# Splitting an output scaling between two engines, moving a gate-row load, and re-timing routing and expert tiles in a fused attention and mixture-of-experts kernel

### What does this kernel compute?

```python
xn = layernorm(x)
Q, K, V = xn @ Wq.T + bq, xn @ Wk.T + bk, xn @ Wv.T + bv
attn = softmax(Q @ K.T / 32) @ V
chosen = argmax(xn @ gate_w.T)            # one of 8 experts for each row
ffn = xn + xn @ expert_w[chosen].T        # top-1 expert
out = x + attn + ffn
```

### What was edited?

The second output tile of a block (`stag[:, D:2*D]`) is scaled by VectorE, under a semaphore of its own, and the first by ScalarE as before. ScalarE's wait for V and for the stored normalized rows, and its three loads of gate rows into `G2`, stand after the 16th eviction of the query stage and no longer ahead of the evictions of `Mt`. The routing pieces run at steps 90 + (0, 3, 4, 5, 6, 7, 8, 11) for 90 + (0, 2, 3, 4, 5, 6, 7, 9), TensorE's two products for them one and two steps later, the first gathers two steps later. Expert tiles begin at step 106 for 104, and follow each other after 27/8 = 3.375 steps for 29/8 = 3.625. The statistics of group 4 come after the first V tile; the subtraction on `G1` and `pass1(0)` come after the last V tile.

```diff
@@ -22,16 +22,16 @@
 NP = 16 * NB
 LEAD = 20
 NX = 39
-C0 = 104
+C0 = 106
 R0 = 90
-ROUTE_AT = {R0 + s: k for k, s in enumerate((0, 2, 3, 4, 5, 6, 7, 9))}
+ROUTE_AT = {R0 + s: k for k, s in enumerate((0, 3, 4, 5, 6, 7, 8, 11))}
 PRE = 8
 G0 = -LEAD
 
 
 def half(n):
 
-    return 2 * C0 + 1 + 29 * n // 4
+    return 2 * C0 + 1 + 27 * n // 4
 
 
 def units_before(c):
@@ -55,7 +55,7 @@
 LAST = max(NP, half(NX - 1) // 2 + 6)
 
 GROUPS = [(i,) for i in range(4)] + [(i, i + 1) for i in range(4, NT, 2)]
-STAT_AFTER = {2: 5, 3: 6, 4: 7}
+STAT_AFTER = {0: 4, 2: 5, 3: 6, 4: 7}
 STAT_AFTER.update({i: i // 2 + 5 for i in range(6, NT - 6, 2)})
 
 
@@ -271,6 +271,7 @@
         t_l = sem("t_l")
         v_l = sem("v_l")
         a_O = sem("a_O")
+        v_O = sem("v_O")
         st_out = sem("st_out")
         cw = sem("cw")
         ld_rc = sem("ld_rc")
@@ -464,7 +465,7 @@
 
             def add_out(b, q):
                 i = 2 * b + q
-                g.wait_ge(a_O, i + 1)
+                g.wait_ge(v_O if q else a_O, b + 1)
                 g.wait_ge(st_base[i % 3], 16 * (i // 3 + 1))
                 g.dma_start(out_h[i * 128:(i + 1) * 128, :], stag[:, q * D:(q + 1) * D],
                             accum_op=Alu.add).then_inc(st_out, 16)
@@ -505,7 +506,7 @@
                 n = (c + 18) // 3
                 if c % 3 == 0 and 0 <= n < 32:
                     cast_w(n)
-                if c == R0 + 10:
+                if c == R0 + 12:
                     g.wait_ge(v_perm, 1)
                     for p in range(4):
                         g.wait_ge(st_xnb[p], 16 * 8)
@@ -595,7 +596,6 @@
                 v.wait_ge(t_tp, i + 1)
                 v.tensor_copy(xnT[:, i * D:(i + 1) * D], (pMb, pEb)[i % 2][:]
                               ).then_inc(v_xnT, 1)
-            stat(4)
             v.wait_ge(ld_bv, 16)
             pV = [pO[0], pO[1], pS]
             for i in range(NT):
@@ -617,15 +617,11 @@
                          logit[:, 8 * i + 41:8 * i + 42])
                     v.drain()
                     v.sem_inc(v_x, 1)
-                if i == 29:
-                    v.wait_ge(ld_g1, 48)
-                    for k in range(2):
-                        v.tensor_tensor(G1[:, k * D:(k + 1) * D], G1[:, k * D:(k + 1) * D],
-                                        G1[:, 2 * D:3 * D], op=Alu.subtract)
-                if i == 30:
-                    pass1(0)
-
-            for i in range(1, NT):
+            v.wait_ge(ld_g1, 48)
+            for k in range(2):
+                v.tensor_tensor(G1[:, k * D:(k + 1) * D], G1[:, k * D:(k + 1) * D],
+                                G1[:, 2 * D:3 * D], op=Alu.subtract)
+            for i in range(NT):
                 pass1(i)
             v.wait_ge(a_cq, 1)
 
@@ -807,6 +803,14 @@
                     sub(SUB_AT[c])
                 if c + LEAD < NP:
                     runmax(c + LEAD)
+                if c % 16 == 15 and 0 <= c < NP - 1:
+                    b = c // 16
+                    v.drain()
+                    v.wait_ge(t_PV, c + 1)
+                    if b >= 1:
+                        v.wait_ge(st_out, 32 * b)
+                    v.tensor_scalar(stag[:, D:2 * D], pO[1][:], linv[:, 1:2], None,
+                                    op0=Alu.mult).then_inc(v_O, 1)
                 if (c + 4) % 16 == 0 and 0 <= (c + 4) // 16 < NB:
                     rowmax((c + 4) // 16)
                 if first:
@@ -886,13 +890,6 @@
             a.copy(ub[:], pM[:, 48:56]).then_inc(a_u, 1)
 
             pX = [pO[0], pO[1], pS]
-
-            a.wait_ge(v_V, NT)
-            for p in range(4):
-                a.wait_ge(st_xnb[p], 16 * 8)
-            for k in range(3):
-                a.dma_start(G2[:, k * D:(k + 1) * D],
-                            gw_h[:, (4 + k) * D:(5 + k) * D]).then_inc(ld_g2, 16)
             for c in range(8):
                 a.wait_ge(t_M, c + 1)
                 a.copy(Mt[:, c * D:(c + 1) * D], pX[c % 3][:]).then_inc(a_M, 1)
@@ -925,6 +922,14 @@
                         :, gq % 2, :, j, :]
                 a.activation(dst, bank[k % 6].rearrange("p (a q) -> p a q", a=2),
                              Act.Identity, bias=vb[:, j:j + 1], scale=1.0).then_inc(a_Q, 1)
+                if k == 15:
+
+                    a.wait_ge(v_V, NT)
+                    for p in range(4):
+                        a.wait_ge(st_xnb[p], 16 * 8)
+                    for r in range(3):
+                        a.dma_start(G2[:, r * D:(r + 1) * D],
+                                    gw_h[:, (4 + r) * D:(5 + r) * D]).then_inc(ld_g2, 16)
                 if j == 7 and gq >= 1:
                     a.wait_ge(a_Q, k + 1)
                     for h in range(2):
@@ -963,9 +968,8 @@
                     a.wait_ge(t_PV, c + 1)
                     if b >= 1:
                         a.wait_ge(st_out, 32 * b)
-                    for q in range(2):
-                        a.activation(stag[:, q * D:(q + 1) * D], pO[q][:], Act.Copy,
-                                     bias=0.0, scale=linv[:, q:q + 1]).then_inc(a_O, 1)
+                    a.activation(stag[:, 0:D], pO[0][:], Act.Copy,
+                                 bias=0.0, scale=linv[:, 0:1]).then_inc(a_O, 1)
                 evict_job(2 * c)
                 j = c + LEAD
                 if j < NP:
@@ -1111,7 +1115,7 @@
                 if k % 2 == 0:
                     t.wait_ge(a_P, c // 2 + 1)
                 if k == 0:
-                    t.wait_ge(a_O, 2 * b - 1) if b else t.wait_ge(a_Q, 64)
+                    t.wait_ge(a_O, b) if b else t.wait_ge(a_Q, 64)
                 if c == NP - 1:
                     for q in range(2):
                         for kt in range(2):
@@ -1125,7 +1129,7 @@
                 for kt in range(2):
                     for q in range(2):
                         if k + kt == 0 and q == 1 and b:
-                            t.wait_ge(a_O, 2 * b)
+                            t.wait_ge(v_O, b)
                         for h in range(2):
                             mm = t.matmul(pO[q][:, h * 512:(h + 1) * 512], ptile(c, kt, q),
                                           V3[:, 2 * k + kt, h * 512:(h + 1) * 512],
@@ -1191,12 +1195,12 @@
                         tr = t.transpose(pM[:, 256 + q * 128:256 + (q + 1) * 128],
                                          mx[:, q:q + 1].to_broadcast([128, 128]), ident[:])
                     tr.then_inc(t_mB, 1)
-                if c == R0 + 1:
+                if c == R0 + 2:
                     t.wait_ge(v_oh, 1)
                     t.matmul(pE[:, 0:256], tri[:, 128:256], ohr[:], start=True, stop=True)
                     t.matmul(pE[:, 256:512], tri[:, 0:128], ohr[:],
                              start=True, stop=True).then_inc(t_cnt, 1)
-                if c == R0 + 8:
+                if c == R0 + 10:
                     t.wait_ge(v_inv, 2)
                     for i in range(NT):
                         mm = t.matmul(pE[:, 0:78], Ar[:, i * 128:(i + 1) * 128],
```

### Where does the old version spend its time?

The page is one execution under the profiler, slowest core; times in us unless marked ns, Lnnn a source line. Parts: engine busy times, 40 slices in busy tenths (PEclk is TensorE's granted clock), DMA queues, the critical chain, the costliest instruction groups (busy, mean ns, idle before and its releaser), DMA issues.

```text
span 1428.6 us, 24923 instructions; the slowest of 8 cores (1411.3 to 1428.6 us)
## 1 busy us (share of the span) xinstructions
PE 1354.7 (95%) x9042; PEld 835.0 (58%) x9042; DVE 772.6 (54%) x1115; ACT 566.5 (40%) x740; POOL 564.8 (40%) x517
## 2 busy tenths in 40 slices
PE   5999589999999999999979999999999999999997
PEld 2455244447666665666646666666666666666653
DVE  4886378875888988889572323232323232322230
ACT  3666023444444444444233434343434343434341
POOL 1012000000445545454245455555464555464564
PEclk9999879999999999999999999999999999999999
DMA  9999954763568987775115776877666868687875
GB/s 224 276 243 215 145 170 152 218 197 123 129 162 148 177 162 163 165 161 142 42 31 164 179 209 170 212 194 205 188 191 182 218 173 207 196 182 193 196 195 142
DMA packets 58903, 251.49 MB, mean 176 GB/s; under 512 B 7616, under 2 KB 8000, under 8 KB 48256
## 3 DMA queue, kind: packets, MB, share of 16 engines
q0 software_dynamic: 28768, 151.27, 48.1%
q1 hardware_dynamic: 25552, 82.38, 18.7%
q10 hardware_dynamic: 4464, 16.25, 3.6%
HBM read 203.22 MB, written 87.29 MB: 203 GB/s over the span
## 4 chain that ended last, share of the span: by engine, by line
PE 74%; DMA 11%; DVE 5%; issue 3%; ACT 2%; DVEq 2%; POOL 2%; ACTq 0%; SPq 0%; POOLq 0%
PE pO L1130 24%; PE pS L1105 23%; PE pE L1147 8%; PE pO L1089 5%; PE pO L1017 4%; DMA s_xnb<-xnb 3%; DMA out<-px 3%; PE pS L1089 2%; DMA We<-s_W,widx 2%; DVE dump L577 2%; PE pS L1017 2%; PE pO L1061 1%; PE pE L1139 1%; ACT stag L967 1%; DVEq L664 1%
## 5 line engine op out<-in xcount | busy, mean ns | idle before, releaser
L1130 PE MATMUL pO<-V,ring 128*128 128x512 bf16 x2040 | 487.2, 382 | 6.1 <-ACT stag L967 5.9
L1105 PE MATMUL pS<-Qb,xnT 128*128 128x256 bf16 x4096 | 488.3, 273 | 3.7 <-DVE run L665 2.6
L1105 PEld LDWEIGHTS pS<-Qb,xnT 128*128 128x128 bf16 x4096 | 399.7, 98 | 99.7 <-issue 7.9
L665 DVE TENSOR_TENSOR run<-run,pS 128x512 f32<-128x512 f32 x240 | 165.0, 688 | 455.9 <-ACT ring L978 433.9
L978 ACT COPY ring<-pS 128x512 f32<-128x512 f32 x256 | 149.7, 585 | 478.1 <-PE pS L1105 459.2
L1130 PEld LDWEIGHTS pO<-V,ring 128*128 128x128 bf16 x2040 | 199.0, 98 | 208.4 <-issue 17.6
L577 DVE SCALAR_TENSOR_TENSOR dump<-px,nmean,G 128x1024 uint8<-128x1024 f32 x192 | 263.7, 1373 | 28.9 <-DMA px<-x 8.4
L447 POOL TENSOR_TENSOR acc<-acc,ring 128x512 f32<-128x512 f32 x112 | 156.1, 1394 | 200.5 <-ACT ring L990 199.5
L450 POOL TENSOR_TENSOR acc<-acc,ring 128x512 f32<-128x512 f32 x112 | 153.1, 1367 | 16.1
L687 DVE TENSOR_TENSOR ring<-ring,pM 128x1024 f32<-128x1024 f32 x128 | 154.6, 1212 | 4.5 <-PE pM L1191 3.2
L1147 PE MATMUL pE<-We,xgT 128*128 128x512 bf16 x624 | 148.1, 380 | 7.6 <-DMA We<-s_W,widx 7.5
(11 more groups left out here) (131 smaller groups left out, 836.8 us busy)
## 6 DMA issues: line engine op xcount, KB each, us to landing
px<-x SPq DMA_DIRECT2D x64, 512.0 KB, 4.5
xin<-x SPq DMA_DIRECT2D x32, 512.0 KB, 7.8
s_W<-ewp POOLq DMA_DIRECT2D x32, 512.0 KB, 9.1
out<-px SPq DMA_DIRECT2D x32, 512.0 KB, 6.1
out<-stag POOLq DMA_DIRECT2D x30, 512.0 KB, 9.7
s_xnb<-xnb SPq DMA_DIRECT2D x32, 256.0 KB, 8.1
s_Q<-Qst ACTq DMA_DIRECT2D x14, 512.0 KB, 5.5
Qb<-s_Q ACTq DMA_DIRECT2D x14, 512.0 KB
```

Source lines behind the costliest of these rows:

```text
L665: v.tensor_tensor(run[:], run[:], ps, op=Alu.max).then_inc(v_max, 1)
L1105: mm = t.matmul(pS[:, o:o + 256], xnT4[:, 2 * k + kt, dc, :], Qb4[:, b % 2, dc, :], start=(dc == 0), stop=(dc == 7))
L1130: mm = t.matmul(pO[q][:, h * 512:(h + 1) * 512], ptile(c, kt, q), V3[:, 2 * k + kt, h * 512:(h + 1) * 512], start=(k + kt == 0), stop=(k = ...
```

### How long did it take before?

| | before |
|---|---|
| time, median of 3 runs | 1427.07 us |
| time of the profiled execution | 1429.98 us |
| its span (slowest core) | 1428.6 us |
| spans of the 8 cores | 1411.3 to 1428.6 us |
| mean granted TensorE clock of the cores | 0.978 to 0.988 |
| TensorE matmul busy | 1354.7 us (95%) |
| VectorE busy | 772.6 us (54%) |
| ScalarE busy | 566.5 us (40%) |
| GpSimd busy | 564.8 us (40%) |

### What did the forecast say?

TensorE, busy for 95% of the span, was taken as the bound, so gains come mostly from its waits: 9.4 + 7 + 4 + 3 = 23 us, 1427 - 23 = 1404 us, 8 times in 10 between 1393 and 1418.

### Did it help?

Slower: a run takes 2.2% more time than it did.

| | before | after |
|---|---|---|
| time, median of the 3 comparable runs | 1427.07 us (1426.97 to 1427.72) | 1459.39 us (1456.52 to 1460.66) |
| ratio after / before | | 1.0221, 95% interval 1.0197 to 1.0246 |
| time of the profiled execution | 1429.98 us | 1460.66 us |
| its span | 1428.6 us | 1459.3 us |
| TensorE matmul busy | 1354.7 us | 1355.3 us |

The kernel became slower by 2.2%. The two TensorE times are of different cores and can't be compared as they stand, because the trace of the one has 9042 matmul records and that of the other 8905. On core 1, with 9042 records both times, the time rose from 1352.2 to 1360.5 us.

The account below looks back on a forecast made before the run.

Parts of the forecast that it names:

- The scaling on VectorE: Block ends: scaling the two output tiles in parallel saves about 4 of the 5.9 us TensorE waited for ScalarE.
- The gate-row load: Ahead of Mt: the 19.6 us wait goes, about 10 us become a new wait, the loop begins about 9.4 us earlier.
- Routing: TensorE's routing waits of 6.1 and 3.2 us: one more step of room each gives back about 7 of 9.3 us.
- Expert tiles: Expert tiles end 7 steps earlier, before the scores run out: about 3 of 7.5 us of waits for We go.
- The way to a slower kernel: At 3.375 steps per tile gathers and scatter don't fit; TensorE waits 1 us more in 38 intervals: 1442 us.

### Why was the prediction wrong?

The forecast was 1404 us; the kernel took 1456.5 to 1460.7 us. One step failed above all, and it outweighs the gains of all the others.

**The scaling on VectorE: forecast 4 us gained, in truth the main cause of the slowdown.** The prediction said that VectorE's running maximum "has already waited for the scores behind that PV, so it finds them ready". The fact was right and the conclusion upside down. Because the maximum waits for the scores and stands ahead of the scaling in VectorE's program, the scaling cannot begin until TensorE has finished the scores, and that is the moment when TensorE wants the tile. ScalarE's scaling, which did no such harm, stands first in its step. What should have run beside the scores ran behind them: TensorE waited 43.7 us in 14 of 15 block ends, with 0.6 us of ScalarE's copy, 0.7 us of maximum and 1.3 us of scaling in a row. Its wait for both tiles on ScalarE had been 5.9 us in all. With both scalings on ScalarE and the rest of the change kept, the kernel took 1411.1 us (mean of nine runs), 1.0% less than before; with only the scaling moved to VectorE, 1485 to 1487 us, 4.3% more. With the same VectorE instruction put ahead of the maximum it took 1419 us. Of the 43.7 us then 15.3 remained, in the six block ends where VectorE is full of other work; the prediction put the 15 tiles more on VectorE at no cost.

**The low clock behind a wait: not in the sum, so put at nothing.** Behind most of the longer waits TensorE ran at 1.2 GHz for a while (behind one of 2.80 us the granted clock was 0.50 for 2.8 us, and six matmuls took 2.72 us for 1.46). Between the changed kernel and the same one with both scalings on ScalarE, TensorE's busy time differs by 16.0 us for the same matmuls (1355.3 against 1339.3), beside 41.1 us of waits. The Trainium skill (page TensorE: Matmul & The Clock Gate, section Loop structure matters more than you think) has VectorE's copy out of PSUM between output tiles as something that doesn't break the engine's warmth, in a loop where the next tile's matmuls follow at once. Here they don't follow at once, and the measurement shows both cases: the six matmuls behind a wait of 1.07 us ran at full clock (1.46 us), those behind one of 3.9 us at half (2.72 us).

**The gate-row load: the mechanism was right, the size too high.** The prediction said that of the 19.6 us ahead of `Mt` about 10 would turn into a new wait, since VectorE's logits set when the attention loop can start, and 9.4 would be gained. A wait of 16.0 us for the first running maximum appeared in the changed kernel (8.2 to 16.0 over the cores). The load moved alone gave 5.5 us (two runs). In its trace the last of the eight cores got past that wait at 322.2 us, for 331.0 before, so 8.7 us sooner. But from there to the end the cores took 1095.6 us (median), for 1091.3, so some 4 us were given back. About 2 of them are the low clock again, now behind the new wait: on core 6 the first 80 score matmuls took 11.4 us for 9.4, the first 3.4 us of them at a granted clock of 0.50. The rest is open. That core 0, whose VectorE had 9.4 us to spare, went on just 9.4 us sooner in the changed kernel (320.8 for 330.3) is in part luck: core 1 had 7.0 us to spare and went on 17.4 us sooner (312.5 for 329.9), core 6 had 10.7 and went on 1.6 us sooner (321.7 for 323.4).

**Routing: right, and rather low.** 7 of 9.3 us were to come back. After the change neither wait is left in TensorE's list (before 6.1 for `Ar` and 3.2 us for `ohr`); with both scalings on ScalarE 0.5 us for `Ar` is.

**Expert tiles: right in sign and size.** 3 of the 7.5 us of waits for `We` were to go; 4.0 us were left on the slowest core, and 0.5 us in the kernel with both scalings on ScalarE, though there 2.8 us of waits for gathered rows (`xg`) came up. As the mean of the eight cores, the waits for both were 6.2 us before and 2.3 us with both scalings on ScalarE. The way to a slower kernel that the prediction named, gathers that don't fit between the closer tiles, did not come about; the kernel became slower by the piece that the prediction had called harmless.

**The shifts in the first stage: put at nothing, and not tested alone.** The statistics of group 4 and `pass1(0)` were moved too. From the kernel before to the one with both scalings on ScalarE, TensorE's waits for the normalized rows (`xnb`) rose from 13.0 to 16.3 us and those for `V` fell from 6.8 to 0.9 us (means of the eight cores).

The three terms whose mechanism held were forecast at 19.4 us (9.4 + 7 + 3). With both scalings on ScalarE, everything else in the change together gave 14 us (1.0% of 1426), with an interval of 7.6 to 20.5 us (the nine runs lie between 1404.0 and 1422.5 us). The spans of the slowest cores in the two traces differ by more, 22.7 us (1428.6 to 1405.9). What each of routing and expert tiles gave was read from the waits and not run alone.

### What carries over to other kernels?

Before work is moved to a less busy engine, read what stands ahead of it in that engine's program and what each of those instructions waits for: an in-order engine gives its idle time only to what comes next. A piece whose deadline is the end of another engine's current operation must stand ahead of anything that waits for that same operation. In this kernel that alone was worth 40 us (1459 against 1419 us). And a gap on TensorE can cost more than its length, since a stretch at half clock may follow it.

### What did the runs show of the hardware?

- Waits on TensorE at the ends of blocks of some 60 to 83 us were enough for the clock to fall: always behind the six of 3.8 to 7.4 us, behind three of the five of 2.35 and 2.80 us, never behind the three of 1.07 us. With the scaling ahead of the maximum it fell behind one of 1.98 us too (six matmuls 1.82 for 1.46 us). The added busy time was over a third of the waits themselves: 16.0 to 41.1 us.
- Scaling a 128x1024 f32 tile from PSUM took 1.28 us on VectorE and 1.11 us on ScalarE in the changed kernel, the same to 0.02 us in all blocks.
